# A four-layer graph network: the edge stages of the default path and of the last layer are put in other places of the program

## The edit

Three things. The default stage h0 moves from behind e5 to between node0 and e1; it now takes the target rows as GpSimd gathered them, transposes them itself and stores both them (`XD`) and its result (`X1H`), and d1 loads `XD` instead of transposing the rows. The node2 stage is cut into 64 chunks ahead of e8 and 36 behind it; e8 stores its rows in a DRAM array `OUT_E`, GpSimd reads them back two blocks ahead and scatters block k when as many groups of four chunks are in the output as the block's last target asks for (`needed`, the last target shifted right by 12, plus 2, at most 25). In the last layer, e7 and e8 get other orders of steps, and the residual of e8 is added by a second TensorE product into the same bank instead of a VectorE addition.

```diff
+NODE2_FIRST = 64
...
+        P_h0 = Phase(sems, BLOCKS, {"tr": 1, "evd": 1, "hid": 1, "relu0": 1, "relu1": 1, **LN}, {"ld": 1, "st": 2})
...
-        P_d1 = Phase(sems, BLOCKS, {"tr": 1, "evd": 1, "vec": 3, "hid": 1, "relu0": 1, "relu1": 1, "g": 1, "sum": 4, **LN},
-                     {"ld": 2, "lf": 3, "st": 2})
+        P_d1 = Phase(sems, BLOCKS, {"vec": 3, "hid": 1, "relu0": 1, "relu1": 1, "g": 1, "sum": 4, **LN},
+                     {"ld": 1, "lf": 4, "st": 1})
...
-        P_h0 = Phase(sems, BLOCKS, {"hid": 1, "relu0": 1, "relu1": 1, **LN}, {"ld": 1, "st": 1})
...
+        P_node2a = Phase(sems, NODE2_FIRST, NODE2, {"ld": 1, "st": 2})
+        P_e8 = Phase(sems, BLOCKS, {"tr": 1, "vec": 3, "g": 1, "msg": 1, "scan": 4, "sum": 2, "sig": 1,
+                                    **LN, "row": 1, "evrow": 1}, {"ld": 2, "lf": 3, "lx": 1, "st": 1})
+        P_node2b = Phase(sems, NODE_CHUNKS - NODE2_FIRST, NODE2, {"ld": 1, "st": 2})
...
                 with sp.Fori(1, last - 2) as i:
                     loads(i + 1, slots(0))
                     stores(i, slots(0))
+                    if done:
+                        done(i)
                 loads(last - 1, slots(last - 1))
                 stores(last - 2, slots(0))
+                if done:
+                    done(last - 2)
                 stores(last - 1, slots(last - 1))
+                if done:
+                    done(last - 1)
+                    done(last)
...
             def load(i, u):
+                P_h0.free(sp, "tr", i, u)
+                gathered(sp, "xd", i, u)
+                yield rows(0, u), XDR[P_h0.at(i, u), :, :]
+
+            def store(i, u):
+                n = P_h0.at(i, u)
+                P_h0.wait(sp, "evd", n)
+                yield XD[n, :, :], P_h0.B["in0"][:, u, :]
+                P_h0.wait(sp, "out", n)
+                yield X1H[n, :, :], P_h0.B["o0"][:, u, :]
+            run(P_h0, (("ld", load),), store)
+            P_h0.all_done(sp)
...
-                P_d1.free(sp, "tr", i, u)
-                gathered(sp, "xd", i, u)
-                yield rows(0, u), XDR[n, :, :]
                 P_d1.free(sp, "vec", i, u)
                 yield P_d1.B["in0"][:, u, :], SUM0[n, :, :]
 
             def late(i, u):
                 n = P_d1.at(i, u)
                 P_d1.free(sp, "sum", i, u)
+                yield P_d1.B["o1"][:, u, :], XD[n, :, :]
                 yield P_d1.B["in1"][:, u, :], SUM1[n, :, :]
                 yield from factors(P_d1, "d", u, n)
 
             def store(i, u):
                 n = P_d1.at(i, u)
-                P_d1.wait(sp, "evd", n)
-                yield XD[n, :, :], P_d1.B["o1"][:, u, :]
...
-                P_h0.free(sp, "y", i, u)
-                yield P_h0.B["in0"][:, u, :], XD[P_h0.at(i, u), :, :]
-
-            def store(i, u):
-                P_h0.wait(sp, "out", P_h0.at(i, u))
-                yield X1H[P_h0.at(i, u), :, :], P_h0.B["o0"][:, u, :]
-            run_groups(P_h0, load, store)
-            P_h0.all_done(sp)
...
+            def last_nodes(P, first):
+
+                def load(i, u):
+                    P.free(sp, "vec", i, u)
+                    yield P.B["in0"][:, u, :], X2[P.at(i, u) + first, :, :]
+
+                def store(i, u):
+                    P.wait(sp, "evrow", P.at(i, u))
+                    chunk = out.rearrange("(k p t) f -> k p (t f)", p=TILE, t=TILES)[P.at(i, u) + first, :, :]
+                    yield chunk[0:112, :], flat(u)[0:112, :]
+                    yield chunk[112:TILE, :], flat(u)[112:TILE, :]
+
+                def done(i):
+
+                    for u in range(4):
+                        P.stored(sp, "st", i, u)
+                    sp.sem_inc(s_nodes_out, 1)
+
+                run_groups(P, load, store, done)
+                P.all_done(sp)
+
+            last_nodes(P_node2a, 0)
...
-                P_e8.free(sp, "add", i, u)
+                P_e8.free(sp, "y", i, u)
                 yield P_e8.B["in1"][:, u, :], X3D[P_e8.at(i, u), :, :]
 
-            run(P_e8, (("ld", load), ("lf", late), ("lx", last)), lambda i, u: ())
+            def store(i, u):
+                n = P_e8.at(i, u)
+                P_e8.wait(sp, "evrow", n)
+                yield OUT_E[n, :, :], flat(u)
+
+            run(P_e8, (("ld", load), ("lf", late), ("lx", last)), store)
+            P_e8.all_done(sp)
+
+            last_nodes(P_node2b, NODE2_FIRST)
...
-            P_node2.all_done(po)
             base = copies[0]
-
-            def body(i, us):
-                for u in us:
-                    n = 4 * i + u
-
-                    scattered(po, i, u)
-                    po.tensor_copy(gidx[:, u, :], idx_last[:, bass.ds(n * TILES, TILES)]).then_inc(s_gcopy, 1)
-                    sems.wait(po, s_gcopy, base + n + 1)
-                    P_e8.wait(po, "evrow", n)
-                    for t in range(TILES):
-                        po.indirect_dma_start(
-                            out, bass.IndirectOffsetOnAxis(ap=gidx[:, u, t:t + 1], axis=0),
-                            rows_out[0:TILE, u, t, :], None, bounds_check=NODES - 1, oob_is_err=False)\
-                          .then_inc(s_final[u], 16)
-            in_groups(po, FOURS, body)
+            po.wait_ge(s_need, 3)
+
+            def fetch_rows(k):
+
+                i, u = divmod(k, 4)
+                scattered(po, i, u)
+                P_e8.landed(po, "st", i, u)
+                po.dma_start(gat[:, u, :, :].rearrange("p t f -> p (t f)"), OUT_E[k, :, :]).then_inc(s_rows_back[u], 16)
+                po.tensor_copy(gidx[:, u, :], idx_last[:, k * TILES:(k + 1) * TILES]).then_inc(s_gcopy, 1)
+
+            for k in (0, 1):
+                fetch_rows(k)
+            for k in range(BLOCKS):
+                if k + 2 < BLOCKS:
+                    fetch_rows(k + 2)
+                i, u = divmod(k, 4)
+                po.wait_ge(s_rows_back[u], 16 * (i + 1))
+                po.wait_ge(s_gcopy, base + k + 1)
+                groups = po.value_load(needed[0:1, 4 * k + 3:4 * k + 4], min_val=1, max_val=NODE_CHUNKS // 4)
+                sems.wait(po, s_nodes_out, groups)
+                for t in range(TILES):
+                    po.indirect_dma_start(
+                        out, bass.IndirectOffsetOnAxis(ap=gidx[:, u, t:t + 1], axis=0),
+                        gat[0:TILE, u, t, :], None, bounds_check=NODES - 1, oob_is_err=False)\
+                      .then_inc(s_final[u], 16)
...
 
             def tr(i, u):
+                P_h0.landed(pe, "ld", i, u)
+                P_h0.free(pe, "out", i, u)
+                to_features(at_bank(P_h0, u, 0), rows_in[0][:, u]).then_inc(P_h0.s("tr"), 1)
+
+            def hid(i, u):
+                P_h0.wait(pe, "evd", P_h0.at(i, u))
+                hidden(P_h0, u, "in0").then_inc(P_h0.s("hid"), 1)
+
+            def y(i, u):
+                P_h0.wait(pe, "relu0", P_h0.at(i, u))
+                P_h0.wait(pe, "relu1", P_h0.at(i, u))
+                mm(at_bank(P_h0, u, 0), C[:, :], P_h0.B["in0"][:, u, :], start=True, stop=False)
+                back(P_h0, u, 0, "w2ca", "w2cb", "a", "b", more=True).then_inc(P_h0.s("y"), 1)
+
+            def var(i, u):
+                variance(P_h0, i, u, 1)
+
+            in_turn(pe, P_h0, [(2, y), (3, var), (1, hid), (0, tr)])
+            P_h0.all_done(pe)
...
-            def tr(i, u):
-                P_d1.landed(pe, "ld", i, u)
-                P_d1.free(pe, "rstd", i, u)
-                to_features(at_bank(P_d1, u, 0), rows_in[0][:, u]).then_inc(P_d1.s("tr"), 1)
-
             def hid(i, u):
                 P_d1.wait(pe, "vec", P_d1.at(i, u))
+                P_d1.free(pe, "rstd", i, u)
                 P_d1.free(pe, "out", i, u)
                 hidden(P_d1, u, "f").then_inc(P_d1.s("hid"), 1)
 
             def var(i, u):
                 variance(P_d1, i, u, 0)
 
-            in_turn(pe, P_d1, [(0, tr), (1, hid), (3, var), (2, y), (1, g)])
+            in_turn(pe, P_d1, [(1, hid), (3, var), (2, y), (1, g)])
...
-            in_turn(pe, P_e7, [(0, hid), (2, h), (2, rows)])
+            in_turn(pe, P_e7, [(2, h), (3, rows), (0, hid)])
...
-                P_e8.wait(pe, "add", P_e8.at(i, u))
-                one(at_bank(P_e8, u, 1), C[:, :], P_e8.B["c"][:, u, :]).then_inc(P_e8.s("y"), 1)
+                P_e8.landed(pe, "lx", i, u)
+                P_e8.wait(pe, "sig", P_e8.at(i, u))
+                acc(at_bank(P_e8, u, 1), (C[:, :], P_e8.B["in1"][:, u, :]), (C[:, :], P_e8.B["c"][:, u, :])).then_inc(P_e8.s("y"), 1)
...
-            in_turn(pe, P_e8, [(3, var), (1, g), (2, y), (0, tr), (3, rows)])
+            in_turn(pe, P_e8, [(1, g), (3, var), (4, rows), (2, y), (0, tr)])
+            P_e8.all_done(pe)
+            node2(P_node2b)
...
+            def ev(i, u):
+                P_h0.stored(ac, "st", i, u)
+                P_h0.free(ac, "y", i, u)
+                P_h0.wait(ac, "tr", P_h0.at(i, u))
+                act(P_h0.B["in0"][:, u, :], at_bank(P_h0, u, 0), ACT.Copy).then_inc(P_h0.s("evd"), 1)
+
```

(85 more changed lines are left out.)

## What the kernel has to compute

```python
edge_index = jnp.stack([src, dst])        # x: 100000 x 64 f32; 25000 edges, sorted by dst
x = _layernorm(x + _L0_gnn_ref(x, edge_index, W1, b1, W2, b2))          # two GCN convolutions
x = _layernorm(x + _L1_gnn_ref(x, edge_attr_64, src, dst, ...))         # gated messages, batch norms
x = _layernorm(x + _L2_gnn_ref(x, edge_index, W, b, gamma, beta))       # (x + agg) @ W, batch norm, relu
x = _layernorm(x + _L3_gnn_ref(x, edge_index, edge_weight1, W1, b1, W2, b2))
return x

def _gcn_layer(x, row, col, ew, W, b):    # the layer of _L3, used twice (relu between, sigmoid behind)
    h = x @ W.T + b                       # row, col: src, dst with a self loop for every node
    norm = dis[r] * w * dis[c]
    return segment_sum(norm * h[r], c)
```

## Where the time went without the edit

| | |
|---|---|
| median of three executions | 4086.62 us |
| profiled execution, time / span of its trace | 4089.82 / 4088.2 us |
| TensorE busy | 2780.5 us (68%) |
| VectorE busy | 2447.3 us (60%) |
| ScalarE busy | 2110.6 us (52%) |
| GpSimd busy | 2270.4 us (56%) |
| from 900 to 1000 us: TensorE busy, its granted clock, GpSimd busy | 34.11 us, 0.57, 80.53 us |
| from 3400 to 3500 us: TensorE busy, GpSimd busy | 98.32 us, 80.76 us |

### Profiler output for the unedited kernel

The page is one execution under the profiler, slowest core; times in us unless marked ns, Lnnn a source line. Parts: engine busy times, 40 slices in busy tenths (PEclk is TensorE's granted clock), DMA queues, the critical chain, the costliest instruction groups (busy, mean ns, idle before and its releaser), DMA issues.

```text
span 4088.2 us, 48752 instructions
## 1 busy us (share of the span) xinstructions
PE 2780.5 (68%) x7590; PEld 1189.7 (29%) x7590; DVE 2447.3 (60%) x4063; ACT 2110.6 (52%) x3413; POOL 2270.4 (56%) x1885
## 2 busy tenths in 40 slices
PE   2963999943476992157887687656655999994541
PEld 1433222221122441112333322223222545552220
DVE  3976333364477887864556953543576777776750
ACT  0222656610133448687887655445422888884541
POOL 6777777788588840087830048760001888303777
PEclk9975999965588995578998788878876999997765
DMA  5358555463577984365554743375664344328740
GB/s 135 95 141 281 161 163 162 140 180 115 174 219 217 296 262 145 137 179 153 176 165 153 233 154 108 88 237 167 192 204 155 101 124 122 105 91 206 188 106 18
DMA packets 413306, 659.42 MB, mean 161 GB/s; under 512 B 110601, under 2 KB 335610, under 8 KB 413088
## 3 DMA queue, kind: packets, MB, share of 16 engines
q1 hardware_dynamic: 323760, 584.90, 46.6%
q0 software_dynamic: 89456, 73.61, 8.1%
HBM read 397.95 MB, written 290.42 MB: 168 GB/s over the span
## 4 chain that ended last, share of the span: by engine, by line
PE 36%; issue 18%; DVE 16%; POOL 15%; ACT 9%; DMA 4%; SPq 1%; DVEq 1%; POOLq 1%; ACTq 0%
PE banks L1010 27%; POOL gat L902 10%; DVE bufs L1946 5%; ACT bufs L1358 4%; DVE bufs L1951 4%; POOL out L969 3%; PE banks L1006 3%; PE banks L1023 3%; PE banks L1060 3%; ACT bufs L1360 2%; DVE bufs L1860 1%; ACT bufs L1536 1%; DVE bufs L2181 1%; DVE carry L1948 1%; DMA ov<-gat 1%
## 5 line engine op out<-in xcount | busy, mean ns | idle before, releaser
L902 POOL DMA_INDIRECT gat<-tab,gidx x1000 | 1332.6, 1333 | 350.2 <-issue 306.8
L1010 PE MATMUL banks<-bufs,mats 128*128 128x500 f32 (+1 forms) x1850 | 857.4, 689 | 214.0 <-DVE bufs L2289 95.3
L1951 DVE TENSOR_TENSOR bufs<-bufs 128x500 f32<-128x500 f32 x825 | 557.1, 679 | 275.5 <-DMA bufs<-rows 132.0
L1010 PE MATMUL banks<-bufs,C 128*128 128x500 f32 x800 | 455.5, 697 | 236.6 <-DVE bufs L1951 140.3
L902 POOL DMA_INDIRECT gat<-in_x,gidx x400 | 522.2, 1305 | 140.6 <-issue 128.8
L893 POOL COPY gidx<-src_info 125x16 int32 (+2 forms) x65 | 18.2, 279 | 983.2 <-DMA tab<-rows_out 979.1
L1010 PE MATMUL banks<-bufs,J 128*128 128x500 f32 x1050 | 533.3, 638 | 27.0 <-ACT bufs L1352 26.9
L1010 PEld LDWEIGHTS banks<-bufs,mats 128*128 128x128 f32 (+1 forms) x1850 | 279.6, 211 | 720.5 <-issue 232.2
L1358 ACT ACTIVATE bufs<-banks,cols 128x500 f32<-128x500 f32 x525 | 350.3, 667 | 194.8 <-PE banks L1010 194.6
L1860 DVE SCALAR_TENSOR_TENSOR bufs<-banks,cols,bufs 128x500 f32<-128x500 f32 x225 | 165.7, 736 | 407.7 <-ACT bufs L1360 407.0
L1000 PE MATMUL banks<-ident,bufs 128*125 128x128 f32 x600 | 163.8, 423 | 357.3 <-DVE carry L1948 198.7
(11 more groups left out here) (222 smaller groups left out, 3676.1 us busy)
## 6 DMA issues: line engine op xcount, KB each, us to landing
x<-bufs SPq DMA_DIRECT2D x200, 250.0 KB
bufs<-x SPq DMA_DIRECT2D x200, 250.0 KB
tab<-rows_out SPq DMA_DIRECT2D x125, 256.0 KB
rows_in<-ov SPq DMA_DIRECT2D x125, 256.0 KB
ov<-gat POOLq DMA_DIRECT2D x60, 512.0 KB, 4.0
bufs<-rows SPq DMA_DIRECT2D x200, 125.0 KB, 4.3
bufs<-in_xt SPq DMA_DIRECT2D x100, 250.0 KB
out<-rows_out SPq DMA_DIRECT2D x100, 224.0 KB
```

The lines of the kernel that those rows point to most:

```text
L902: po.indirect_dma_start(dst[0:TILE, u, at, :], None, source, bass.IndirectOffsetOnAxis(ap=gidx[:, u, t:t + 1], axis=0), bounds_check=bound ...
L1010: return mm(dst, w, v, start=True, stop=True)
L1951: return v.tensor_tensor(out, a, b, op)
```

## On the chip

Run time went down by 2.9%.

The kernel after takes 3969.89 us (median of four, 3965.01 to 3972.89) against 4088.64 us for the kernel before, measured beside it: a ratio of 0.971, with a 95% interval from 0.9693 to 0.9727. It is faster by 119 us, where 206 us were forecast; 3969.89 lies outside the range of 3825 to 3935 us.

The account below looks back on a forecast made before the run. Bounds: GpSimd's gathers around h0's new place, h0 alone at its old place, the scatter at the end. Terms -114 + 15 - 5 - 77 - 25 = -206 us from 4088 us gave 3880 us, range 3825 to 3935 us.

Parts of the forecast that it names:

- the term of 10 us per block for e8: Last edge stage, no longer waiting for the scatter: about 10 us per block with store and read-back, 250 us.
- The forecast was 855 us: Start of node2 to the end: 352 + 250 + 198, 25 for stage fronts, 30 for the last scatter.
- the last scatter behind the nodes: End of the program: scatter of the last two blocks behind the last nodes, 30 us.
- the 25 us that were booked for stage fronts: From node2 on: 25 us for two more stage fronts, as node2 is cut around e8.
- 114 us forecast: Old place of h0, 2393 to 2507 us: it bounds the chain alone there, and the move removes 114 us.
- Its price in front of e1: h0's new place: it fills a wait, e1 catches up at 7 us per block; 15 us charged for e1's later end.
- h0 costs about as much in front of e1 as at its old place: h0's new place: about as much work as before, where it took 114 us, but filling a wait.
- the lighter d1: d1 after the move of h0: may give back 5 us.
- 25 us forecast: e7, 233 us before: new turns take TensorE's product out of VectorE's way, 1 us per block, 25 us gained.
- 104 us by the start of h1: Move of h0, net: 114 us removed, 15 us charged for e1's later end, 5 us back from d1.
- 77 us at the end: From node2 on: most of the scatter runs under e8 and the second node part; end at 4011 against 4088 us.
- The strongest way to the other side: e1 114 us later, DMA transfers stretch e8 to 14 us per block, nodes 20 us: about 4120 us; slower had 0.02.

Follow-up runs that it names:

- e7: Not a run: the kernel's stage ahead of node2, in the last layer; 233.0 us in the kernel before, 191.7 us in the kernel after.
- e2: Not a run: a stage of the kernel whose load starts at 1318.17 us in the kernel before and 1341.46 us in the kernel after.

## Review

### Why the prediction was wrong in size

**The main cause.** The change was forecast to bring 206 us and brought 119 us. The missing time lies in e8, the last edge stage: it was put at 10 us per block, 250 us, and took 12.9 to 13.2 us per block, 335 us in all. The new orders of the last layer closed a ring: the end of VectorE's `source` (its first step for a block) for the newest block releases TensorE's weight product, the variance product of an older block stands behind it, ScalarE's Ln and Exp behind that, and VectorE's normalisation, which needs them, stands first in its next turn. VectorE waited up to 5.3 us in every turn. With the variance product put ahead of the weight product, and nothing else changed, e8 took 264 us and the kernel 3898.76 us; with VectorE's normalisation put behind the sums instead, the kernel took 3900.89 us. The ratio to the kernel before fell from 0.971 to 0.9524 and 0.9532. The ring's 71 us are all but 14 us of what e8 took beyond its 250 us.

**The step that failed** is the term of 10 us per block for e8. It was read from busy shares of e8 in the kernel before (VectorE 70 of 100 us, DMA 0.97), and the new orders of steps were put at nothing there. For the old orders the figure is right: until the scatter held it back, e8 took 10.0 us per block in the kernel before (15 turns from 3716.06 to 3866.18 us). With the new ones it took 12.9 to 13.2 us, and no engine that it waits for was full (TensorE and VectorE 27 of 50 us, the DMA engines at 0.73 to 0.80). The prediction looked at what each engine has to do, not at who stands behind whom. The diff shows it: `(1, g)` before `(3, var)` on TensorE and `(3, last)` first on VectorE. The kernel before had the variance first, and its VectorE had the segment sums of another block between.

**What the new end is worth.** From the start of node2 to the end of the span the kernel before takes 931.9 us, the changed kernel 941.7 us, and the one with the variance ahead 3895.1 - 3023.14 = 872.0 us. The forecast was 855 us. So the idea (the output's nodes in two parts, e8 between them, the scatter under both) was right and worth 60 us, and the order of two products ate all of it. With the ring cut a block takes 9.9 us, where 10 were forecast, at a DMA share of 0.91 to 0.97. Its e8 of 264 us is 24 such turns and 25 us ahead of the first and behind the last L2438, the head of VectorE's sums. In the changed kernel the rest of this sum came out well: the first node part up to e8's load took 363 us, where 352 were forecast, the second 201 us (198), and the last scatter behind the nodes 40 us (30). These 24 us are about the 25 us that were booked for stage fronts.

**The move of h0, the default stage: right mechanism, the cost in front of e1 too small.** Removing h0 from its old place took 110 us off the chain (the lead of the kernel after goes from -23.3 us at e2's load, 1318.17 to 1341.46, to +86.9 us at h1), with 114 us forecast. Its price in front of e1 was put at 15 us and measured 30.6 us. GpSimd shows it best: both kernels end the first pass of gathers for the edges (ov0) at the same time, and the next pass starts when e1's last table rows have landed. First the kernel before, then the kernel after (timeline of GpSimd, the idle time before in brackets):

```profile
1079.19 0.59 POOL L916 DMA_DIRECT2D ov<-gat  x1 [0.90 <-DMA gat<-tab,gidx]
1116.16 0.19 POOL L893 COPY gidx<-src_info 125x16 int32<-125x16 int32 x1 [36.37 <-DMA tab<-rows_out]
```

```profile
1079.37 0.60 POOL L949 DMA_DIRECT2D ov<-gat  x1 [2.10 <-DMA gat<-tab,gidx]
1146.78 0.20 POOL L926 COPY gidx<-src_info 125x16 int32<-125x16 int32 x1 [66.81 <-DMA tab<-rows_out]
```

The step that missed is that h0 costs about as much in front of e1 as at its old place. It took from 822 to 965 us, 143 us and not 114 us. It now also transposes and stores the target rows: TensorE had 400 products in it and was busy for 122 us, against 300 and 103 us at the old place. The other 10 us were not taken apart. E1 started at 968 us with a store of gathered blocks, took 179 us to its last table rows, 7.2 us per block where 7 were estimated, and so ended behind the gather. By e2's load 7 of the 30.6 us had come back (23.3 us), with 5 forecast for the lighter d1; that d1 gave them is likely and not shown by itself. The kernel before with this move alone ran 85.8 us faster (4007.95 against 4093.71 us).

**E7: right mechanism, more than forecast.** The new orders take TensorE's product out of VectorE's way: 25 us forecast, 41 us in the traces (233.0 to 191.7 us). The forecast put the wait at 1 us per block; in the kernel before VectorE waited 48.1 us in 25 times for this product (line L2294 of its program), 1.9 us per block, and in the kernel after 1.5 us in all. With the old orders of e7 put back the kernel took 4020.7 us, 45 us more by the ratios.

**The sum.** Forecast: 104 us by the start of h1, 25 us in e7, 77 us at the end, 206 us. Measured: 87, 41 and -10 us, 119 us with 0.6 us between h1 and e7 and the rounding. That the misses of 17 and 16 us cancel is luck; the third, 87 us, is the miss. The strongest way to the other side that the prediction named (e8 at 14 us per block) came close in size, 13.2 us, but from an order of steps and not from transfers: the DMA engines had room, at 0.73 to 0.80, as long as the ring held. Its time of about 4120 us is wrongly added up: 99 us more for h0 (114 instead of 15), 100 us more for e8 and 20 us for the nodes on 3880 us give 4099 us.

The Trainium skill's page "Perfetto Trace Analysis", in "Identifying the Most-Contended Engine", says that the engine with the highest occupancy (for the DMA engines, the HBM utilization) is the most contended one and is to be optimized first. In e8 of the changed kernel GpSimd had the highest busy share, 41 of 50 us, and it does not set the pace: with the variance product ahead GpSimd was as busy, and e8 took 9.9 us per block and not 12.9 us. Here the measurement decides against that rule.

The same page of the Trainium skill, in "Optimization Strategy", says to look at the gaps of an engine and at what releases them. In e8 this leads to the cause: 5.28 us before VectorE's normalisation, released by Exp. That section of the Trainium skill also says that a gap that repeats can mean too few buffers. Here a gap of 5.2 us a turn (83.5 us in 16 turns) fell to 22.0 us in 16 turns with the same buffers, by the order of two steps.

### What to carry to other kernels

When steps of several blocks are woven in fixed turns, write down the ring before judging an order: for each engine the first step of a turn, what releases it, and what stands ahead of that on the releasing engine. A step that needs a long chain behind it (variance, Ln, Exp, normalisation) belongs ahead of the newest block's work on the engine that releases the chain, or late enough in the consumer's turn that the chain passes behind other work. A pace measured under one order of steps is no figure for another order: e8 went from 10.0 to 12.9 us per block with less work for VectorE. A stage moved into another's wait is free only as far as the stage behind it can catch up: count that stage's own pace from the later start, and the moved stage's time with the work that it takes on, not the idle share.

### What was not expected of the hardware

The DMA share fell when the stage became slower and rose to its old height when the ring was cut: 0.73 and 0.80 of the 16 engines at 187 and 204 GB/s while the ring held, 0.91 and 0.97 at 239 and 249 GB/s without it, with the same transfers per block. So DMA engines that are busy for nearly all of the time moved well under the 281 to 296 GB/s that other stretches of the same kernels show in the page's slices. The scatter is not needed for that. In the kernel before, e8's first stretch has a DMA share of 0.99 at 249 GB/s, and the first scatter starts only at 3742.90 us (columns: window, length, busy us of TensorE, its weight loads, VectorE, ScalarE and GpSimd, granted clock, DMA share, GB/s):

```profile
3700.00:3750.00 50.00, 18.43 (x45) 9.18 (x46) 30.88 (x46) 16.72 (x20) 6.06 (x6) 0.67 0.99 249
```

Which of e8's loads makes the difference was not tried.
